# Loads at the edge of a product reordered, and weight loads spread in halves and moved to another issuing engine

**Trace summary.** The page is one execution under the profiler, slowest core; times in us unless marked ns, Lnnn a source line. Parts: engine busy times, 40 slices in busy tenths (PEclk is TensorE's granted clock), DMA queues, the critical chain, the costliest instruction groups (busy, mean ns, idle before and its releaser), DMA issues.

```text
span 4375.8 us, 69463 instructions; the slowest of 8 cores (4345.3 to 4375.8 us)
## 1 busy us (share of the span) xinstructions
PE 4257.9 (97%) x21344; PEld 1957.0 (45%) x21344; DVE 2115.7 (48%) x3480; ACT 1403.7 (32%) x2461; POOL 1585.6 (36%) x1522
## 2 busy tenths in 40 slices
PE   6999999999999999999999899999999999999996
PEld 3444444444444444444444344444444444444442
DVE  0245766666666666666663444433332333233344
ACT  0034455455555554554553111111111212110000
POOL 1023443444433443443333211124442344334455
PEclk9999999999999999999999999999999999999998
DMA  9757576565566566556535967757775777569896
GB/s 161 154 109 121 113 130 124 116 128 124 115 127 128 114 128 127 115 127 126 116 83 129 199 185 202 199 169 237 223 241 161 231 229 241 181 202 287 252 269 200
DMA packets 479862, 724.51 MB, mean 166 GB/s; under 512 B 203048, under 2 KB 321960, under 8 KB 447848
## 3 DMA queue, kind: packets, MB, share of 16 engines
q1 hardware_dynamic: 393048, 417.88, 36.8%
q0 software_dynamic: 20640, 177.63, 22.6%
q10 hardware_dynamic: 65808, 124.55, 8.0%
HBM read 667.85 MB, written 250.61 MB: 210 GB/s over the span
## 4 chain that ended last, share of the span: by engine, by line
PE 92%; DMA 3%; SPq 2%; DVE 1%; issue 1%; POOL 0%; ACT 0%; DVEq 0%; POOLq 0%; ACTq 0%
PE PS L730 48%; PE PS L816 39%; SPq L550 2%; PE PS L775 1%; DMA AR<-xt 1%; DMA AR<-AR 1%; PE PS L789 1%; PE PS L811 1%; PE PS L796 1%; PE PS L783 1%; DMA AR<-wu_bf 0%; DVE AR L1218 0%; DMA out_fm<-AR 0%; PE PS L839 0%; PE PS L740 0%
## 5 line engine op out<-in xcount | busy, mean ns | idle before, releaser
L730 PE MATMUL PS<-AR 128*128 128x512 bf16 x10240 | 2262.8, 380 | 25.9 <-DMA AR<-xt 22.3
L816 PE MATMUL PS<-AR 128*128 128x512 bf16 x8192 | 1826.6, 384 | 21.8 <-DMA AR<-wo_bf 13.4
L730 PEld LDWEIGHTS PS<-AR 128*128 128x128 bf16 x10240 | 1003.9, 98 | 1224.4 <-issue 40.8
L816 PEld LDWEIGHTS PS<-AR 128*128 128x128 bf16 x8192 | 808.7, 99 | 1017.5 <-issue 124.5
L1361 POOL TENSOR_TENSOR AR<-AR 128x512 f32<-128x512 f32 x248 | 364.2, 1469 | 1120.1 <-ACT AR L966 1119.8
L1169 DVE TENSOR_TENSOR AR<-PS,AR 128x512 f32<-128x512 f32 x256 | 177.0, 692 | 1080.7 <-PE PS L816 1069.3
L1081 DVE SCALAR_TENSOR_TENSOR AR<-AR 128x256 f32<-128x256 bf16 x1152 | 602.3, 531 | 167.9 <-ACT AR L861 83.6
L966 ACT ACTIVATE AR<-AR 128x512 f32<-128x512 f32 x256 | 161.3, 630 | 1184.5 <-DVE AR L1169 1179.8
L1335 POOL TENSOR_TENSOR AR<-AR 128x512 f32<-128x512 f32 x128 | 162.1, 1266 | 901.7 <-DVE AR L1124 893.6
L1019 DVE CAST AR<-PS 128x512 bf16<-128x512 f32 x320 | 219.7, 687 | 383.5 <-PE PS L730 382.6
L1096 DVE TENSOR_SCALAR AR<-PS 128x512 f32<-128x512 f32 x256 | 165.0, 686 | 315.2 <-PE PS L775 315.1
(11 more groups left out here) (111 smaller groups left out, 2214.9 us busy)
## 6 DMA issues: line engine op xcount, KB each, us to landing
AR<-win_t POOLq DMA_DIRECT2D x79, 1024.0 KB, 8.7
AR<-wu_bf SPq DMA_DIRECT2D x72, 1024.0 KB, 7.5
AR<-wo_bf SPq DMA_DIRECT2D x58, 1024.0 KB, 5.9
wo_bf<-wout_t POOLq DMA_DIRECT2D x32, 1024.0 KB, 15.1
wu_bf<-wup_t POOLq DMA_DIRECT2D x32, 1024.0 KB, 13.8
r_sp<-AR ACTq DMA_DIRECT2D x128, 256.0 KB, 5.5
AR<-r_sp SPq DMA_DIRECT2D x128, 256.0 KB, 6.3
h1f_sp<-AR ACTq DMA_DIRECT2D x128, 256.0 KB, 4.3
```

The source lines that it names most:

```text
L730: mm = e.matmul(ps[0:128, 0:TT], wcols(i, dc), xsl(it, dc), start=(dc == 0), stop=(dc == 31))
L816: mm = e.matmul(ps[0:128, 0:TT], w2(tile_of[G], dc), ysl(tt, dc), start=(dc == 0 and mat == 0), stop=(dc == 31))
```

**Starting point.**

| what | value |
|---|---|
| time, median of 3 runs | 4389.47 us (4355.2 to 4510.11) |
| profiled execution, its own time | 4377.33 us |
| span of its slowest core (core 4) | 4375.8 us |
| spans of the 8 cores | 4345.3 to 4375.8 us |
| mean granted TensorE clock, by core | 0.983 to 0.991 |
| busy, share of the span: PE, DVE, POOL, ACT | 97%, 48%, 36%, 32% |
| AR<-wo_bf issued by ScalarE x6, median issue to landing | 14.1 us |
| AR<-wo_bf issued by SyncE x58, median issue to landing | 5.9 us |
| transposing load of line 550 x32, median time at the issuing engine | 1.35 us |
| idle time at the end, 4340 us to 4376 us | PE busy 0.00 us |

**Computes.**

```python
proj = hidden @ in_proj_w.T                # gate 4096, hbc 6144, dt 64
xBC  = silu(conv4(hbc));  x, B, C = split(xBC)
state = state * exp(dt*A) + (dt*x) outer B  # scan over the tokens, 64 heads
y    = state . C + x * D
yn   = rmsnorm_by_group(y) * norm_weight * silu(gate)
h    = layernorm(hidden + yn @ out_proj_w.T)
out  = layernorm(h + h @ W_up.T + lora_delta(h, top1(h @ gate_w.T)))
```

**Patch.**

- Weight tiles of the projection are loaded as two halves of 2048 columns, the second 4 steps after the first; the casts of wout_t and wup_t to DRAM are cut in halves of 64 rows, and have steps of their own.
- The operand tables mv_sp and st_sp get a layout in which 4 stores replace 32; the steps around them shift.
- ScalarE's loads of the first two product tiles (w2) wait also for the third and fourth quarter of the transposed yn of token tile 1; GpSimd's 32 gate loads of that tile wait for all four quarters.
- Product tiles from the seventh on are issued by ScalarE behind its Square of the group before, no longer by SyncE.
- The loads of ag and bstT move from ahead of group 0 to groups 14 and 20.

```diff
-    steps += [(4.0 * m_last[w_before(i)] + 5, 1, ("w", i)) for i in range(5, 79)]
-    steps.append((t_unit[NU - 1], 3, ("w", 79)))
+    steps += [(4.0 * m_last[w_before(i)] + 5 + (4 if i < 77 else 0.1) * h, 1, ("w", i, h)) for i in range(5, 79) for h in range(2)]
+    steps += [(4.0 * m_last[w_before(i)] + 13 + 4 * h, 1, ("pc", i - 8, h)) for i in range(8, 72) for h in range(2)]
+    steps += [(t_unit[NU - 1], 3, ("w", 79, h)) for h in range(2)]
...
-    steps += [(t_tab + 12 + 2 * k, 1, ("E", k)) for k in range(NCH // 4)]
-    steps += [(t_tab + 13 + 2 * k, 1, ("F", k)) for k in range(NCH // 4)]
+    steps += [(t_tab + (15 + 2 * k if k > 0 else 12), 1, ("E", k)) for k in range(NCH // 4)]
+    steps += [(t_tab + 16 + 2 * k, 1, ("F", k)) for k in range(NCH // 4)]
...
-                for g in range(8):
-                    for lo in range(2):
-                        src = bass.AP(ar16, (lo * 64 + g * 8) * 2 * ARENA_F32 + O_HL // 2,
-                                      [[2 * ARENA_F32, 8], [128, NCH], [1, 128]])
-                        row = g * NCH * 16 + lo * 8
-                        e.dma_start(bass.AP(mv_sp, row * 1024, [[1024 + 128, 8], [16 * 1024, NCH], [1, 128]]),
-                                    src).then_inc(d_mvw, 16)
-                        e.dma_start(bass.AP(st_sp, row * 128, [[128, 8], [16 * 128, NCH], [1, 128]]),
-                                    src).then_inc(d_mvw, 16)
+                for lo in range(2):
+                    src = bass.AP(ar16, lo * 64 * 2 * ARENA_F32 + O_HL // 2,
+                                  [[2 * ARENA_F32, 64], [128, NCH], [1, 128]])
+                    e.dma_start(bass.AP(mv_sp, lo * 64 * 1152, [[1152, 64], [2 * 64 * 1152, NCH], [1, 128]]),
+                                src).then_inc(d_mvw, 16)
+                    e.dma_start(bass.AP(st_sp, lo * 64 * 128, [[128, 64], [2 * 64 * 128, NCH], [1, 128]]),
+                                src).then_inc(d_mvw, 16)
...
         for G in range(NG):
-            for n in w2_at[G]:
-                load_w(e, n)
...
             elif kind == "w2":
                 n, = n
-                e.wait_ge(d_pc, 16 * 64)
+                e.wait_ge(d_pc, 16 * 128)
                 e.wait_ge(p_mm, m_last[78 - n] + 1)
+                e.wait_ge(d_gy[1][2 + n], 16 * 4)
                 load_w(e, n)
...
                 e.dma_start(rows((r_sp, z_sp)[mat], L, oc * 128, 128, tt * TT, TT), r).then_inc(d_rs[G % 3], 16)
+            for n in w2_at.get(G + 1, ()):
+                load_w(e, n)
...
+        def load_half(i, h):
+            k, t = tiles[i]
+            dst = w_last[h] if i == 79 else wtile(i)[:, 2048 * h:2048 * h + 2048]
+            e.dma_start(dst, rows(win_t, DM, (t + 32 * (k == "h")) * 128, 128, 2048 * h, 2048)).then_inc(w_sem(i)[0], 16)
...
+            elif kind == "pc":
+                n, h = n
+                e.dma_start(rows((wo_bf, wu_bf)[n // 32], DM, (n % 32) * 128 + 64 * h, 64, 0, DM),
+                            rows((wout_t, wup_t)[n // 32], DM, (n % 32) * 128 + 64 * h, 64, 0, DM)).then_inc(d_pc, 16)
...
         e.wait_ge(p_mm, m_done[2] + 1)
+        for k in range(4):
+            e.wait_ge(d_gy[1][k], 16 * 4)
         load_gates(1, range(32))
...
-        e.dma_start(bstT[0:32, :], rows(loraB_st, DM, 0, 32, 0, DM)).then_inc(d_bst, 16)
-        e.dma_start(ag, rows(ag_in, 2048, 0, 128, 0, 2048)).then_inc(d_ag, 16)
         for G, (mat, oc, tt) in enumerate(group):
+            if G == 14:
+                e.dma_start(ag, rows(ag_in, 2048, 0, 128, 0, 2048)).then_inc(d_ag, 16)
+            if G == 20:
+                e.dma_start(bstT[0:32, :], rows(loraB_st, DM, 0, 32, 0, DM)).then_inc(d_bst, 16)
```

More of the change, by code:

```diff
@@ L99, in build_mamba @@
     hbc_sp = dint("hbc_sp", CONV, L, BF16)
-    mv_sp = dint("mv_sp", NCH * 8 * 16, 1024, BF16)
-    st_sp = dint("st_sp", NCH * 8 * 16, 128, BF16)
+    mv_sp = dint("mv_sp", NCH * 2 * 64, 1152, BF16)
+    st_sp = dint("st_sp", NCH * 2 * 64, 128, BF16)
     tab_sp = dint("tab_sp", 4 * 128, 8 * GW, F32)
@@ L350, in w_sem @@
         if i == 79:
-            return d_wx[0], 48
-        return (d_wx[i - 2], 16) if i in (2, 3, 4) else (d_w[i % 2], 16 * (1 if i < 2 else (i - 1) // 2))
+            return d_wx[0], 64
+        return (d_wx[i - 2], 32) if i in (2, 3, 4) else (d_w[i % 2], 32 * (1 if i < 2 else (i - 1) // 2))
     def w_before(i):
@@ L386, in build_mamba @@
     steps += [(t_first + 7.3 + k, 1, ("tr", k)) for k in range(5)]
-    steps += [(t_tab - 2, 1, ("mvz",)), (t_tab + 20.5, 1, ("mvw",)), (t_tab + 24.5, 1, ("mv", 0)), (t_tab + 24.6, 1, ("mv", 1))]
+    steps += [(t_tab - 2, 1, ("mvz",)), (t_tab + 23.5, 1, ("mvw",)), (t_tab + 26.5, 1, ("mv", 0)), (t_tab + 26.6, 1, ("mv", 1))]
     for u, t in enumerate(t_unit):
@@ L573, in sync_prog @@
                 e.wait_ge(g_mv, 1)
-                for k in range(8):
-                    e.dma_start(bass.AP(mv_sp, k * 2048, [[16384, 128], [1, 2048]]), mvz).then_inc(d_mvw, 16)
+                for k in range(9):
+                    e.dma_start(bass.AP(mv_sp, k * 2048, [[18432, 128], [1, 2048]]), mvz).then_inc(d_mvw, 16)
             elif kind == "mvw":
-                e.wait_ge(d_mvw, 16 * 8)
+                e.wait_ge(d_mvw, 16 * 9)
                 e.wait_ge(v_hl, NCH // 4)
-                for g in range(8):
-                    for lo in range(2):
-                        src = bass.AP(ar16, (lo * 64 + g * 8) * 2 * ARENA_F32 + O_HL // 2,
-                                      [[2 * ARENA_F32, 8], [128, NCH], [1, 128]])
-                        row = g * NCH * 16 + lo * 8
-                        e.dma_start(bass.AP(mv_sp, row * 1024, [[1024 + 128, 8], [16 * 1024, NCH], [1, 128]]),
-                                    src).then_inc(d_mvw, 16)
-                        e.dma_start(bass.AP(st_sp, row * 128, [[128, 8], [16 * 128, NCH], [1, 128]]),
-                                    src).then_inc(d_mvw, 16)
+                for lo in range(2):
[5 more added lines that the diff above has]
+                                src).then_inc(d_mvw, 16)
             elif kind == "mv":
@@ L590, in sync_prog @@
                 if u == 0:
-                    e.wait_ge(d_mvw, 16 * 40)
+                    e.wait_ge(d_mvw, 16 * 13)
                 if u < 2:
@@ L595, in sync_prog @@
                     e.wait_ge(PA.sem, PA.at(u - 2, "m1"))
-                e.dma_start(mv[u % 2][0:16, :], rows(mv_sp, 1024, u * 16, 16, 0, 1024)).then_inc(d_mv[u % 2], 16)
-                e.dma_start(st[u % 2][16:32, :], rows(st_sp, 128, u * 16, 16, 0, 128)).then_inc(d_mv[u % 2], 16)
+                g, c = u // NCH, u % NCH
+                e.dma_start(mv[u % 2][0:16, :], bass.AP(mv_sp, c * 147456 + g * 9216, [[73728, 2], [1024, 8], [1, 1024]])
+                            ).then_inc(d_mv[u % 2], 16)
+                e.dma_start(st[u % 2][16:32, :], bass.AP(st_sp, c * 16384 + g * 1024, [[8192, 2], [128, 8], [1, 128]])
+                            ).then_inc(d_mv[u % 2], 16)
             elif kind == "tab":
@@ L1224, in pool_prog @@
     def pool_prog(e):
+        def load_half(i, h):
+            k, t = tiles[i]
+            dst = w_last[h] if i == 79 else wtile(i)[:, 2048 * h:2048 * h + 2048]
+            e.dma_start(dst, rows(win_t, DM, (t + 32 * (k == "h")) * 128, 128, 2048 * h, 2048)).then_inc(w_sem(i)[0], 16)
         def load_tile(i):
[L1226 to L1231, removed]
+            for h in range(2):
+                load_half(i, h)
         def load_gates(tt, ics):
@@ L1264, in pool_prog @@
             if kind == "w":
-                i, = n
-                if i == 79:
+                i, h = n
+                if h == 1:
+                    pass
+                elif i == 79:
                     e.wait_ge(v_conv, 6 * NKB)
                     e.wait_ge(a_tap, 6 * NKB)
-                    e.wait_ge(d_mvw, 16 * 40)
+                    e.wait_ge(d_mvw, 16 * 13)
                 else:
                     e.wait_ge(p_mm, m_last[w_before(i)] + 1)
[L1272 to L1276, removed]
+                load_half(i, h)
+            elif kind == "pc":
+                n, h = n
+                e.dma_start(rows((wo_bf, wu_bf)[n // 32], DM, (n % 32) * 128 + 64 * h, 64, 0, DM),
+                            rows((wout_t, wup_t)[n // 32], DM, (n % 32) * 128 + 64 * h, 64, 0, DM)).then_inc(d_pc, 16)
             elif kind == "hb":
```

**Predicted.** TensorE, busy 97% of the span, bounds the kernel. Edge 2 us lost, wide writes and halves 6 us won, ScalarE loads 2 us won: net 6 us won, from 4377 us to 4371 us, range 4345 to 4402 us.

**After the run.** Change in run time: -0.48%.

| | before | after |
|---|---|---|
| median of 15 runs | 4374.06 us | 4351.98 us |
| ratio | 1 | 0.9952 (95% interval 0.9933 to 0.9970) |
| profiled execution: spans of the cores | 4345.3 to 4375.8 us | 4320.7 to 4345.0 us |
| mean granted clock, by core | 0.983 to 0.991 | 0.991 to 0.993 |

The kernel became about 21 us faster (0.48% of 4374 us). All ratios here are taken over executions in which no die ran disturbed; one experiment had too few of them for a ratio, and one was executed only once. To see where, I cut each core's execution at the start times of TensorE's weight loads in the trace: the projection (first to last projection matmul), the edge (from there to the first load of product group 13), the rest of the output product (to group 129), and the up product (to the last load of group 256).

A forecast was written before the change was run, and what follows sets the result against it.

The forecast's parts named there:

- the 2% that had a chance of 0.93: Whole kernel: time within 2% of before, chance 0.93, against 0.03 for faster and 0.04 for slower.
- the projection's term: Projection: wide operand writes and spread halves give back at most its short waits, 6 us in all.
- What the wide writes and the halves give back: Projection: at most its short waits, 4.0 us of them for line 1304; 6 us won in all.
- a share for order: Projection: an unsized part of the 6 us won, beside the short waits such as 4.0 us for line 1304.
- The edge: Output product's edge: 18 us new wait at the start and 5 us left behind, against 21.2 us: 2 us lost.
- The order of events: Output product's edge: first tile issued only after transposes, at 2451 us; TensorE starts at 2459 to 2465, 16 to 22 late.
- the 21.2 us of core 4: Output product's edge before: TensorE waits 13.4 us for wo_bf tiles and 7.8 us for the gate multiply.
- The late weight loads by ScalarE: Late product tiles: may end part of the 4.6 us wait for wu_bf, each awaiting add and square; 2 us won.
- The risk named as the strongest: 64 last groups: late tiles behind ScalarE's in-order work land late; 1 us each gives 4440 us.

**Why the prediction was right or wrong.**

The main cause of the measured gain: three stalls of TensorE at the start of the scan (3.9 us for an operand copy, 3.6 to 8.4 us for an eviction, 2.1 to 6.5 us for GpSimd's multiply, which waited for a transposed tile near 405 us) are gone or, for the eviction, down to at most 2.9 us, with most of the time at 1.2 GHz behind them, and the projection is 22.6 us shorter, 2386.6 us for 2409.2 us as a mean of the cores. With the wide writes and their steps alone it was 10.8 us shorter, with the halves alone 9.1 us, with both 21.5 us. The forecast was 6 us faster for the whole, 4371 us in a range of 4345 to 4402 us; 4351.98 us was measured, 21 us faster. The time lay in the range, and within the 2% that had a chance of 0.93, but the range was wide beside the effect, and that says little for the sum: the projection's term was 16.6 us too small, and 7.4 us lost in the up product were missing, which partly made up for it.

- **What the wide writes and the halves give back: mis-sized, 6 us forecast and 22.6 us measured.** The prediction took only one row, the wait of 4.0 us for GpSimd's multiply, and a share for order. It left out the waits of 3.9 us for the operand copy and 3.6 us for the eviction, which stood in the same view of TensorE's waits, and it left out the clock. On core 4 the waits between 195 and 800 us came to 15.4 us before (4.0 + 3.9 + 3.6 + 2.0 + 1.6 + 0.3) and 3.6 us (2.0 + 1.6) after, 11.8 us less; the projection got 20.7 us shorter there. Of the rest, about 9 us, the slow stretches at this place cost about 6.6 us (5 us each at a granted clock of 0.72, 0.60, 0.70 and 0.66, each taken times what it lacks to 1.00), and 5 us at 0.82 near 2380 us cost about 1 us; what is left was not traced. The 16 projection matmuls behind a wait of 3.93 us took 5.37 us in place of 3.62 us. The Trainium skill, "TensorE: Matmul & The Clock Gate", Part 1, has it that "the default state is throttled, and activity releases the throttle"; the trace agrees here, 0.72 and 0.60 in the 5 us with that wait and the 5 us behind it, and 1.00 where the wait is gone. Each us of these waits was worth 1.75 us of time on core 4 (20.7 / 11.8), the most of any core, and 1.56 us as a mean of the eight (22.6 / 14.5).
- **The edge: 2 us lost forecast, no effect clear of the spread measured.** The order of events was as forecast: TensorE waited 13 to 17 us for its first tile, a mean of 15.0 us against a forecast of 16 to 22 us with 18 in the sum, and later stalls followed (1.5, 0.9 and 7.5 us on the slowest core, against 5 us forecast). All waits of the stage together came to 22.7 us as a mean of the cores, for 23 us forecast. What it was compared with, the 21.2 us of core 4, was near the mean of 22.4 us, though single cores had 8.3 to 31.0 us. The stage took 109.6 us for 115.0 us, and 107.4 us with the edge part alone; but seven kernels without that part took 105.8 to 115.0 us, and the same instructions with only a padded table 106.4 us. So the 5.4 us cannot be put down to the change.
- **The late weight loads by ScalarE: 2 us won forecast, no difference in time measured alone (0.9991, interval 0.9975 to 1.0007).** In the profile the up product took 933.1 us for 936.9 us, and 933.6 us in a kernel with SyncE's loads. The risk named as the strongest, that these loads come late behind ScalarE's own work, did not show.
- **Missing from the sum: the up product got 7.4 us longer.** The wide table takes 4.5 MB and not 4 MB and shifts all DRAM tensors declared behind it. With that one number alone changed, and no instruction moved, the kernel took 1.0023 of its time (1.0004 to 1.0043) and the up product 945.1 us; with the whole change and the table declared last, 0.9929 (0.9899 to 0.9959) and 926.5 us. The whole change, timed again beside its own kernel before, stood at 0.9960 (0.9940 to 0.9979). The step from there to the table last is some 13 us, but the intervals overlap and the two ran on different chips. In the stage it is clear: 939.1 and 944.3 us with the wide table in front, 926.5 us with it last, by loads that took 8.7 to 10.0 us to land in place of 6.5 to 7.9 us. Not all of that is the old place won back, since the kernel with the ScalarE loads alone and the table at its old size took 933.1 us; the other 6.6 us stay open. The Trainium skill, "DMA: Bandwidth & Descriptors", Latency and other measured facts, tells of copies whose rate depends on the row pitch in HBM, with full rate again after 4 KiB of padding, and calls channel aliasing an inference. No run here changed a pitch of a tensor that the up product reads; what differs is the order and size in which the tensors are declared, and so where they lie; their addresses were not measured, nor why the place matters.
- **The same stage before and after is not always the same.** In groups 13 to 128 four cores of the kernel before took 833 to 835 us and all others 815 us, at a clock under 1.00 with no idle time. The whole change showed 815 to 818 us in one execution and up to 829 us in another, on a chip where only die 0 did so, and two kernels without most of the change (the padded table alone, the shifted steps alone) took 815 to 816 us on every core. So this goes with chip and execution, and the 8.5 us of difference between the two profiles are not the change's.

**What to carry to other kernels.**

Count a short stall of TensorE with the slow stretch behind it, and on all cores, since the slowest core is a different one each time: here 14.5 us of waits, as a mean of the cores, were worth 22.6 us. Before a few us of a stage are put down to a change, look at what the stage takes in kernels that leave it alone: the edge varied by 9 us. When the size of a DRAM buffer changes, declare it behind the buffers that a stage with waits for its loads reads, or measure the padding alone; a table that grew by 0.5 MB cost some 10 us, about as much as a whole part of the change won in the projection. An engine that only issues DMAs is still a queue in order: 32 small issues ahead of one store held up two other engines by way of it.

**What the runs showed of the hardware.**

The size of one table declared ahead of the others mattered by about 1% in the up product: 945.1 us with a padded table and nothing else, 933.6 to 940.1 us in the kernels with the table at its old size and SyncE's loads. With ScalarE's loads it was 933.1 us with the table at its old size, and 926.5 us in the whole change with the wide table last, where no core was apart from another by more than 0.6 us.

TensorE's clock also fell without a wait. Core 4 of the kernel before, 2940 to 3240 us, busy throughout:

```profile
2940.00:3240.00 300.00, 300.00 (x1440) 134.96 (x1439) 101.78 (x138) 58.19 (x93) 132.29 (x93) 0.95 0.77 234
```

The granted clock is 0.95 there and was 1.00 in the same groups on cores 0 to 3. In shorter stretches it is seen not to fall to half:

```profile
3003.00:3007.00 4.00, 4.00 (x17) 1.63 (x15) 0.00 (x0) 0.63 (x1) 1.48 (x2) 0.81 0.66 185
```

Between 2560 and 3380 us cores 4 and 5 had 19 such falls to 0.81, cores 6 and 7 had 21, of 4 to 6.5 us each, at the same moments within a pair. On core 4 they last 101 us together, which at 0.81 costs some 19 us, the difference between 833 and 815 us. It came and went by die and by chip, with the same kernel; what sets it stays open.
